# First stage of a graph layer: W2 product with the ReLU's result stationary and the bias laid in by a product, in place of W2 stationary, a copy with bias and transposes

## The diff under test

TensorE makes the message with the hidden units stationary: for each 128 nodes a 128x128 piece of n_hid is loaded and w2d's 64 columns stream through it, so that the result has one node per partition at once. One bf16 product of three rows of ones with b2s lays 2 * b2 into the 512 columns of the bank ahead of them, and the eight products add to it. The ScalarE pass to n_mT, the transposes and the bank and semaphores between them go, and the message is ready one slot earlier, so that VectorE's sum and the store to HBM move one slot earlier too. ScalarE's first ReLU now waits for the message of the chunk before where it waited for its N_MT. The W2 product as a whole is the same number of multiplications.

```diff
@@ -283,7 +282,7 @@
 
         bank_pair = [ctx.enter_context(nc.psum_tensor(f"bank_pair{b}", [P, 2, 512], F32)) for b in range(4)]
         bank = [bank_pair[b // 2][:, b % 2, :] for b in range(8)]
-        N_TURN, N_MT, N_HID, N_MSG, N_NBR = bank[0], bank[1], bank[2:4], bank[4:6], bank[6:8]
+        N_TURN, N_HID, N_MSG, N_NBR = bank[0], bank[2:4], bank[4:6], bank[6:8]
         E_CAT, E_HID, E_MSG, E_SUM = bank[0], bank[1], bank[2:4], bank_pair[2:4]
 
         consts = sem("consts")
...
@@ -481,13 +478,13 @@
                     sp.wait_ge(n_h_set, t)
                     sp.wait_ge(n_nbr_set, t)
                     sp.dma_start(chunk_rows(T, t - 1).rearrange("p (i o) w -> p i (o w)", o=2), n_row[w][:]).then_inc(row_stored[w], 16)
-                if not isinstance(t, int) or t >= 3:
-                    sp.wait_ge(n_out_set, t - 2)
-                    sp.dma_start(chunk_rows(out, t - 3), n_out[1 - u][:]).then_inc(out_stored[1 - u], 16)
+                if not isinstance(t, int) or t >= 2:
+                    sp.wait_ge(n_out_set, t - 1)
+                    sp.dma_start(chunk_rows(out, t - 2), n_out[u][:]).then_inc(out_stored[u], 16)
 
             slot_loop(sp, node_slot, (0, 4), 4)
             slot_loop(sp, node_slot, (4, NCH - 6), 4)
-            slot_loop(sp, node_slot, (NCH - 6, NCH + 3), 4)
+            slot_loop(sp, node_slot, (NCH - 6, NCH + 2), 4)
 
             for b in range(BB):
                 sp.wait_ge(row_stored[b], 16 * len(range(b, NCH, BB)))
...
@@ -706,7 +703,7 @@
             def relu_node(t, half):
                 act.wait_ge(n_hid_made, t * 2 + (half + 1))
                 if half == 0:
-                    need(act, n_mT_made, t)
+                    need(act, n_msg_made, t)
                 nc.scalar.activation(n_hid[:, half], N_HID[half][:], ACT.Relu, bias=b1c[:]).then_inc(n_hid_set, 1)
 
             def square_node(t, u):
@@ -731,10 +728,6 @@
                     need(act, row_stored[w], (k * 16 if w < 3 else k * 16 - 16))
                     nc.scalar.copy(n_row[w][:].rearrange("p i (b r) -> p i b r", r=RANKS)[:, :, 0:PAIR // RANKS:PAIR // RANKS - 1, :],
                                    N_NBR[1 - u][:, 0:R * RANKS].rearrange("p (i o r) -> p i o r", o=2, r=RANKS)).then_inc(n_nbr_set, 1)
-                if not isinstance(t, int) or 2 <= t <= NCH + 1:
-                    act.wait_ge(n_mT_made, t - 1)
-                    need(act, n_msg_made, t - 2)
-                    nc.scalar.activation(n_mT[:], N_MT[:], ACT.Identity, bias=b2dc[:]).then_inc(n_mT_set, 1)
                 if older:
                     relu_node(t - 1, 0)
                 if not isinstance(t, int) or t + 1 < NCH:
...
@@ -1085,11 +1078,11 @@
                     need(dve, n_nbr_made, t - 1)
                     vec.tensor_tensor(hot[u][:], each(dl_slot[:, :, bass.ds(t, 1)].rearrange("p t o -> p (t o)"), P),
                                       node_row[:].unsqueeze(1).to_broadcast([P, TILES, P]), ALU.is_equal).then_inc(n_hot_set, 1)
-                if not isinstance(t, int) or t >= 3:
-                    dve.wait_ge(n_msg_made, t - 2)
-                    dve.wait_ge(n_xh_set, t - 2)
-                    need(dve, out_stored[1 - u], (k * 2 + (v // 2 if u else v // 2 - 1)) * 16 - 16)
-                    vec.tensor_tensor(n_out[1 - u][:], N_MSG[1 - u][:].rearrange("p (r d) -> p r d", d=D), n_xh[(v + 1) % 4][:], ALU.add
+                if not isinstance(t, int) or t >= 2:
+                    dve.wait_ge(n_msg_made, t - 1)
+                    dve.wait_ge(n_xh_set, t - 1)
+                    need(dve, out_stored[u], (k * 2 + v // 2 - 1) * 16)
+                    vec.tensor_tensor(n_out[u][:], N_MSG[u][:].rearrange("p (r d) -> p r d", d=D), n_xh[(v + 2) % 4][:], ALU.add
                                       ).then_inc(n_out_set, 1)
 
             sum_node(0, 0, 0)
...
@@ -1267,18 +1260,17 @@
                                       ids[:, i, bass.ds(t, 1), part, :, :].rearrange("p o h r -> p (o h r)"),
                                       start=(part == 0), stop=(part == PARTS - 1))
                     last.then_inc(n_nbr_made, 1)
-                if not isinstance(t, int) or 2 <= t <= NCH + 1:
-                    pe.wait_ge(n_mT_set, t - 1)
-                    need(pe, n_out_set, t - 3)
-                    for i in range(TILES):
-                        last = turn(N_MSG[u][:, i * P:(i + 1) * P], n_mT[:, i * P:(i + 1) * P], ident[:])
-                    last.then_inc(n_msg_made, 1)
                 if not isinstance(t, int) or 1 <= t <= NCH:
-                    need(pe, n_mT_set, t - 1)
+                    need(pe, n_out_set, t - 2)
+                    to = N_MSG[1 - u]
+                    mm(to[:], ones_b[0:PARTS, :], flat(b2s[0:PARTS]), start=True, stop=False)
                     for half in range(2):
                         pe.wait_ge(n_hid_set, t * 2 + (half - 1))
-                        last = mm(N_MT[half * D:(half + 1) * D, :], w2d[:], n_hid[:, half], start=True, stop=True)
-                    last.then_inc(n_mT_made, 1)
+                        for i in range(TILES):
+                            r = 2 * i + half
+                            last = mm(to[:, r * D:(r + 1) * D], n_hid[:, half, i * P:(i + 1) * P], w2d[:],
+                                      start=False, stop=(half == 1 and i == TILES - 1))
+                    last.then_inc(n_msg_made, 1)
                 if live:
                     pe.wait_ge(n_hT_set, t + 1)
                     for half in range(2):
```

More of the change, by code:

```diff
@@ L236, in gnn_layer @@
         n_xh = [tile_f(f"n_xh{b}") for b in range(BB)]
-        n_mT = sb("n_mT", [P, TILES * P])
         n_hT = sb("n_hT", [P, TILES * P])
@@ L335, in gnn_layer @@
         n_hid_set = sem("n_hid_set")
-        n_mT_made = sem("n_mT_made")
-        n_mT_set = sem("n_mT_set")
         n_msg_made = sem("n_msg_made")
@@ L747, in _ @@
             slot_loop(act, node_slot, (4, NCH - 2), 4)
-            slot_loop(act, node_slot, (NCH - 2, NCH + 2), 4)
+            slot_loop(act, node_slot, (NCH - 2, NCH + 1), 4)
             GROUPS = LCOLS // TILES
@@ L1105, in _ @@
             slot_loop(dve, node_slot, (LEFT_AT, NCH - 2), 4)
-            slot_loop(dve, node_slot, (NCH - 2, NCH + 3), 4)
+            slot_loop(dve, node_slot, (NCH - 2, NCH + 2), 4)
             at_left = [0]
@@ L1290, in _ @@
             slot_loop(pe, node_slot, (4, NCH - 2), 4)
-            slot_loop(pe, node_slot, (NCH - 2, NCH + 2), 4)
+            slot_loop(pe, node_slot, (NCH - 2, NCH + 1), 4)
             pe.wait_ge(n_out_set, NCH)
```

## The computation

```python
h = jnp.maximum(_layernorm(x, axis=-1), 0.0)
def mlp(x):
    return jax.nn.relu(x @ W1 + b1) @ W2 + b2        # 128 -> 128 -> 64
m_ij = mlp(jnp.concatenate([h_i, h_j], axis=-1))
m_ji = mlp(jnp.concatenate([h_j, h_i], axis=-1))
out = x + nodes + segment_sum(m_ij, i) + segment_sum(m_ji, j)   # nodes = h
```

## The kernel as it stood

| | |
|---|---|
| time, median of 3 (lowest to highest) | 1383.93 us (1383.09 to 1385.31) |
| profiled execution, its time and its span | 1386.27 us, 1384.5 us |
| TensorE matmul busy over the span | 917.2 us (66%) |
| VectorE, ScalarE, GpSimd busy over the span | 826.7, 532.6, 738.4 us |
| first and last step of the node stage on TensorE | 181.58 us and 633.70 us (start) |
| 400 to 500 us: TensorE, VectorE, ScalarE, GpSimd busy | 99.07, 86.42, 73.24, 29.20 us |
| granted TensorE clock, 400 to 500 us | 1.00 |

### Profiler output for the unedited kernel

How to read it: one execution, slowest core, us unless ns; L and a number is a source line. 1 busy time by engine, 2 the same in 40 slices (tenths; PEclk the granted TensorE clock), 3 DMA queues, 4 the chain that set the end, 5 groups by cost and what they waited for, 6 DMA issues and landing times.

```text
span 1384.5 us, 28096 instructions
## 1 busy us (share of the span) xinstructions
PE 917.2 (66%) x8262; PEld 560.9 (41%) x8262; DVE 826.7 (60%) x1609; ACT 532.6 (38%) x1110; POOL 738.4 (53%) x682
## 2 busy tenths in 40 slices
PE   0001079999799999992006508888788888888851
PEld 0001035445355555551003305655566556565640
DVE  7499988988888888881000304555555555555540
ACT  0001057677577777772002103333333333333320
POOL 2305537457222222225772377777777777777731
PEclk9999999999899999996555557999999999999985
DMA  4000035556455555551210137777777677776731
GB/s 144 24 3 23 0 116 181 173 174 190 134 178 186 182 181 182 189 172 58 71 33 12 8 19 216 214 211 219 207 212 221 204 215 215 222 213 201 223 122 14
DMA packets 123610, 199.46 MB, mean 144 GB/s; under 512 B 26237, under 2 KB 39392, under 8 KB 123488
## 3 DMA queue, kind: packets, MB, share of 16 engines
q1 hardware_dynamic: 101858, 179.07, 39.2%
q0 software_dynamic: 20832, 19.93, 9.2%
q10 hardware_dynamic: 896, 0.20, 0.1%
HBM read 114.85 MB, written 84.27 MB: 144 GB/s over the span
## 4 chain that ended last, share of the span: by engine, by line
PE 37%; POOL 29%; issue 14%; DVE 12%; DMA 5%; ACT 2%; SPq 0%; DVEq 0%; POOLq 0%; ACTq 0%
POOL shared L646 20%; PE bank_pair L1280 7%; PE bank_pair L1266 7%; PE bank_pair L1286 7%; PE bank_pair L1258 4%; PE bank_pair L1274 4%; POOL shared L638 3%; DMA shared<-table,idx 3%; POOL out_dram L651 3%; POOL table L632 2%; PE bank_pair L1335 2%; DVE shared L896 1%; DVE shared L894 1%; PE bank_pair L1303 1%; PE bank_pair L1327 1%
## 5 line engine op out<-in xcount | busy, mean ns | idle before, releaser
L646 POOL DMA_INDIRECT shared<-table,idx x392 | 392.5, 1001 | 119.5 <-issue 114.3
L611 POOL TENSOR_TENSOR n_xh<-nx,n_row 128x512 f32<-128x512 f32 x98 | 124.7, 1273 | 285.6 <-DVE hot L1086 270.7
L1155 DVE TENSOR_TENSOR shared<-bank_pair,shared 128x256 f32<-128x256 f32 x98 | 41.6, 425 | 246.1 <-ACT shared L789 246.1
L785 ACT COPY shared<-bank_pair 128x512 f32<-128x512 f32 x98 | 57.3, 585 | 247.9 <-PE bank_pair L1327 247.9
L710 ACT ACTIVATE n_hid<-bank_pair,b1c 128x512 f32<-128x512 f32 x196 | 133.6, 683 | 35.3 <-PE bank_pair L1286 35.3
L1327 PE MATMUL bank_pair<-ident,shared 128*64 128x128 f32 x392 | 60.8, 279 | 112.3 <-DMA shared<-table,idx 112.2
L1323 PE MATMUL bank_pair<-shared 128*64 128x64 f32 x1568 | 117.0, 231 | 13.6 <-DVE shared L1136 8.7
L1266 PE MATMUL bank_pair<-ids,hot 128*128 (+1 forms) x1176 | 115.3, 177 | 3.5 <-issue 0.2
L1258 PE MATMUL bank_pair<-ident,n_row 128*128 128x128 f32 x392 | 65.7, 291 | 77.3 <-DVE n_row L1081 77.3
L1280 PE MATMUL bank_pair<-n_hid,w2d 128*64 128x512 f32 x392 | 113.9, 632 | 0.3 <-ACT n_hid L710 0.3
L1286 PE MATMUL bank_pair<-n_hT,w1s 64*128 64x512 f32 x392 | 112.5, 651 | 0.4 <-ACT n_hT L725 0.4
(11 more groups left out here) (284 smaller groups left out, 1612.0 us busy)
## 6 DMA issues: line engine op xcount, KB each, us to landing
shared<-table SPq DMA_DIRECT2D x99, 288.0 KB, 2.8
table<-n_row SPq DMA_DIRECT2D x98, 288.0 KB, 2.4
out_dram<-shared SPq DMA_DIRECT2D x99, 256.0 KB, 2.0
nx<-in_x_dram SPq DMA_DIRECT2D x98, 256.0 KB, 2.8
out_dram<-n_out SPq DMA_DIRECT2D x98, 256.0 KB, 2.0
shared<-out_dram SPq DMA_DIRECT2D x98, 256.0 KB
shared<-window_dst SPq DMA_DIRECT2D x98, 128.0 KB
shared<-table,idx POOLq DMA_INDIRECT x392
```

Source lines behind the costliest of these rows:

```text
L611: nc.gpsimd.tensor_tensor(n_xh[t % BB][:].rearrange("p (i o) d -> p i (o d)", o=2), nx[t % BB][:].rearrange("p (i o) d -> p i (o d)", o=2) ...
L646: pool.indirect_dma_start(out=rows[t % GB][:, i, :], out_offset=None, in_=T_words, in_offset=bass.IndirectOffsetOnAxis(ap=idx[:, i, t:t + ...
```

## Timing with the edit

New time over old: 1.1196, so slower.

The kernel with the change took 1556.76 us (median of 4, 1537.29 to 1568.66) against 1384.62 us (1383.09 to 1386.5). It is 172 us slower, where 64 us were forecast (1448 us), and well above the range. By the executions in the fast state alone, from which every ratio in this document is taken, it is 1.1196 times as long, 95% interval 1.109 to 1.1301. Its executions spread over 2%, those of the kernel before over 0.3%, and the longer ones had the lower granted clock: 0.779 in the mean of the one of 1568.66 us, 0.788 in the one of 1537.29. The profiled execution is the one of 1568.66 us, with a span of 1566.9 us.

A forecast was written before the change was run, and what follows sets the result against it. The prediction took TensorE's steps, one behind another, to bound the node stage: 2.20 us added less 1.56 removed, +0.64 us per chunk or +63 us over 98 chunks, with two smaller terms, giving 1448 us, range 1430 to 1468.

The forecast's parts named there:

- TensorE bounds the node stage: Node stage, 400 to 500 us: TensorE's steps make 99.6% of the chain of waits; a chunk costs their sum, 98 chunks.
- The removed steps: Node stage, TensorE: four transposes of n_mT at 0.55 us and the W2 products at 1.01, together 1.56 us per chunk.
- the added ones: Node stage, TensorE: eight f32 products at 1.90 us and one bf16 bias product at 0.30, 2.20 us per chunk.
- The way to the other side: Node stage: new products' loads hide behind neighbours, eight cost 0.95 us, chunk loses 0.3 us, kernel 1355 us; faster 0.04.
- The surplus of the twelve neighbour products: Node stage: 0.94 us in one chunk, 1.56 the next; surplus might grow with TensorE instructions, 10 us at most, 5 taken.
- The stage ends one slot earlier: End of the node stage: one pipeline slot less, worth 2 to 4 us back.

## Looking back

### Why the prediction was wrong

The main cause of the measured outcome is TensorE's clock. With the change it stood at 0.62 from 400 to 500 us, where it had been 1.00; it went back and forth between 2.4 and 1.2 GHz, and a chunk that costs about 4.8 to 5 us at the full clock cost 7.50 at half. That it is the clock, and that the mix of TensorE's work sets it, is shown by a run with the same eight stationary loads, each followed by 128 columns in place of 64: more work, clock 1.00, 1420.29 us against 1556.76. Of the 172 us that the change lost, 136 came back with the clock. As the wider products cost some 5 us themselves (0.05 us a chunk), I estimate the clock's part at about 141 us, and the work's at about 30. That the kernel would be slower came true; most of the size has a cause that the prediction did not have.

Point by point:

- **TensorE bounds the node stage, and a chunk costs the sum of its steps.** Right. After the change the chain of that stretch is again TensorE's steps, and the growth per chunk, 6.46 against 4.58 us, gives over the stage's 97 intervals 182.4 us, the whole difference of the spans.
- **The removed steps (the old W2 products and four transposes) are worth 1.56 us, the added ones cost 2.20, in all +63 us.** The added ones are right in size, at the full clock alone. The eight products took 1.93 us where 1.90 was said, the bias product 0.32 where 0.30 was said. The price was taken from the edge stage, where four such products took 0.95 us, and that was the right row to borrow. The way to the other side that was named, loads hiding behind columns so that the kernel ends at 1355 us, did not come: it is the columns that hide behind the loads.
- **The step that failed: the sum was made at the clock of the kernel before.** Every term was read where the clock was 1.00, and I never asked whether it would stay there with another mix of products. The change takes out two steps that stream much for each load (128x512 products and 128-column transposes) and puts in 16 instructions that each load a 128x128 f32 tile and stream 64 columns. At the low clock the eight products took 3.61 us where 1.90 was said, and a chunk 7.50 us, against 4.77 to 5.02 in chunks wholly at the full clock. The low clock slowed all of TensorE's long steps, also those that the change doesn't touch: the first layer's pair went from 1.06 to 2.01 us from start to start. The one rival that I named had the time ending on the fast side; a lower clock was not named.
- **The surplus of the twelve neighbour products would grow with the number of instructions.** Wrong in sign, and small. At the full clock, in the run with 128 columns, they took 0.39 and 1.51 us in alternate chunks, where they had taken 0.89 and 1.49. That is 0.24 us a chunk given back, and most of the reason that this run cost +33 us (1420.29 against 1386.93) and not the +63 of the sum. The transposes of n_row gave back a little more: from start to start 0.61 us before and 0.52 in this run, in the mean of 190 to 600 us. Where the stall of 1.5 us comes from was not tried.
- **The stage ends one slot earlier, worth 2 to 4 us.** No run shows it apart, and little of it can be seen: from the start of the last W2 product to the end of the span it was 753.1 us before and 752.6 after.

With this mix of work, busy time is no guide to the clock. It fell behind the eight products at 216 us while TensorE was busy for every microsecond around. The Trainium skill, page "TensorE: Matmul & The Clock Gate", section "HAM oscillation — how this bites in real kernels", names idle gaps of TensorE, left by waits, as what brings the clock down, and keeping TensorE fed as the remedy. The kernel before agrees with it in one place: TensorE waited 8.2 us for VectorE's n_row, and the clock was down from 1.00 to 0.50 when it went on at 371.56 us, and back at 1.00 by 378 us. By that rule alone the change should have kept its clock at 216 us, as there was no gap around it. The measurement decides: the clock fell with no gap in the record. The ends of matmuls are modelled in it, though, so that short idle times of the array inside the stretch of load-bound products would not show. The two levels which that page gives under "What's actually happening" agree with the trace, 1.00 and 0.50 and nothing between them but averages.

How high a product stands in the array matters, too: with three bias products per chunk that use 3 of the array's 128 rows the clock was 0.55 (1639.39 us), and with the same three using all 128 rows, 125 of them zeros, it was 1.00 (1426.82 us). With the bias product left out, so that the bias is missing from the result, it was 0.55 (1546.74 us), so less work is no cure either. That the low clock comes from TensorE working too hard, or from the f32 loads alone, is ruled out by these runs and the one with 128 columns. What they leave is that the mix decides, by how much is streamed through the height of the array beside the loads; that as a rule is an argument from two runs, not more. The order counts as well: with the same instructions, but both first-layer products between the fourth and the fifth of the eight W2 products, the clock fell at 230 us and stayed at 0.50 to the stage's end (1672.78 us), and no run says why.

### What to carry to other kernels

When a change swaps products that stream many columns per stationary load for ones that stream few, price the sum at both clock levels (here 4.8 to 5.0 us and 7.50 us a chunk) and name the low clock as a rival, however full TensorE looks; the profile shows it first in untouched instructions that got slower. Of the two forms of a product, the one that puts the small matrix in the stationary place streams more and was the faster here, even with a copy and transposes to pay for it. If the short form is needed, try wider streams behind the same loads before judging it: here they cost 0.05 us a chunk and gave 136 us back, though the kernel was still 2.4% slower than before.

### What the runs showed of the hardware that was not expected

- 128 columns in place of 64 behind a 128x128 f32 load cost 1.98 in place of 1.93 us for 16 instructions, at the full clock: at these widths such a product is bound by its load.
- Streaming zeros can hold the clock: the columns added in the run with 128 columns were zeros, and so were 125 of the 128 rows of the full-height bias products,, and the clock was 1.00 in both.
- The granted clock in the records can be wrong for a whole stage. In the run with the parted first-layer products it says 1.00 from 400 to 500 us while the transposes take 1.11 us, as they do at 0.50 elsewhere (0.66 at the full clock). Of the run with both first-layer products between the W2 products, executions of 1672.78 and 1676.52 us record a mean clock of 0.966 and 0.978, and a shorter one, of 1649.49 us, records 0.709. A step whose duration at each level is known is the better witness.
- Two products that use one half of the array's rows each took 2.08 us together, and 2.07 us each when four other products stood between them, both at the low clock. The Trainium skill, page "TensorE: Matmul & The Clock Gate", section "Part 3: Packing small matmuls — row/col tiling", says that products on different tiles of the array run concurrently; the trace agrees, and adds that the overlap was lost when they weren't neighbours.
